# Setup, projection and attention of an adaLN transformer block in one program, with part of the setup moved into the attention

### What does this kernel compute?

```python
# B=2 sequences of S=2048 tokens, width 256, 16 heads of 16, window 128, 8 experts of width 1024
mod = (silu(c) @ wmod).reshape(B, 6, 1, -1)
sa, ca, ga, sb, cb, gb = (mod[:, i] for i in range(6))
ga = (2 * (ga >= 0) - 1) * maximum(abs(ga), 0.25)
gb = (2 * (gb >= 0) - 1) * maximum(abs(gb), 0.25)

def attn(h):   # causal, each query sees itself and the 127 keys before it
    q, k, v = h @ Wq.T, h @ Wk.T, h @ Wv.T        # [B, S, 256] -> 16 heads
    scores = q_chunk . [k_prev_chunk, k_chunk] / 4   # chunks of 128 queries, band mask
    return (softmax(scores) . [v_prev_chunk, v_chunk]) @ Wo.T

def ffn(h):    # one shared expert, and one of 8 by argmax of the logits
    shared = (gelu(h @ w1s) * (h @ w2s)) @ w3s
    e = argmax(h @ Wg)
    return shared + (gelu(h @ W1[e]) * (h @ W2[e])) @ W3[e]

h = layernorm(x) * (1 + ca) + sa
x = x + ga * attn(h)
h = layernorm(x) * (1 + cb) + sb
return x + gb * ffn(h)
```

### What was edited?

Setup, projection and attention become one block, in which each engine goes on from one part to the next without a barrier, and semaphores take the barriers' place. The tokens of tile 0 are loaded ahead of the weights; GpSimd writes most of the constants behind the first rstd. The four rows of the modulation are computed in chunk 0 of the attention, one in each quad, into a PSUM bank that the attention owns, and VectorE bounds both gates in chunk 1, with four instructions each where it had five. The loads for chunks 1 and 2 are issued in the last two tiles of the projection. The zeros of the sorted h rows are stored in 13 smaller pieces, in chunks 3 to 15. The raw Wq, Wk and Wv lie in a buffer that is shared with the experts' weights, and the PSUM tiles of projection and attention are the same banks.

```diff
-def setup(nc, g, dram):
+def setup(nc, g, dram, t):
@@ SyncE, setup
         sp.dma_start(cond[:], ...)
+        load_tokens(sp, g, dram, 0, 0)
         sp.dma_start(wmod[:, :, 0:2 * D], ...)
         for i, w in enumerate(("wq", "wk", "wv")):
...
-                for m in range(2):
-                    load_tokens(sp, g, dram, m, m)
+        load_tokens(sp, g, dram, 1, 1)
+        for m in range(2, 4):
+            sp.wait_ge(g.x_in[m % 2], 16)
+            load_tokens(sp, g, dram, m, m % 2)
         sp.dma_start(wmod[:, :, 2 * D:6 * D], ...)
...
@@ GpSimd: constants for the layernorm and ident first, the rest behind the first rstd
+    def pool_first(pool):
...
+        pool.sem_inc(g.ident_ready, 1)
+
+    def pool_later(pool):
+        order = OwnOrder(pool, pool_own, 6)
+        order(nc.gpsimd.memset(zeros[:], 0.0))
...
+        pool.sem_inc(g.masks_ready, 1)
@@ project
                 for m in range(3):
                     per = find_rstd(m, m % 2, m * per)
+            if m == 0:
+                later(pool)
...
-                for b in range(B):
-                    act.wait_ge(s["rows_done"], b + 1)
-                    nc.scalar.activation(g.gate_a[:, b, :], qk_ps[:, b, 0, 0:D], ACT.Copy)
...
+        act.wait_ge(g.cols_ready, 2)
                 evacuate_h(0, 0, 0)
...
                 per = take_stats(0, 0, 0, 0)
-                take_stats(1, 1, 0, per)
                 normalise(0, 0)
+        columns(dve)
+        take_stats(1, 1, 0, per)
+        weights(dve)
                 take_stats(2, 0, 1, 2 * per)
                 normalise(1, 1)
                 rest_of_h(0, 0)
...
-                pe.wait_ge(g.wmod_rest_in, 16)
-                for b in range(B):
-                    for half in range(2):
-                        for k in range(KD):
-                            last_ins = nc.tensor.matmul(
-                                qk_ps[:, b, half, :], g.cond_wide[:, k, b, :],
-                                g.wmod[:, k, 2 * D + half * 512:2 * D + (half + 1) * 512],
-                                start=(k == 0), stop=(k == KD - 1))
-                    last_ins.then_inc(s["rows_done"], 1)
+        pe.wait_ge(g.ident_ready, 1)
                 transpose_h(0, 0)
-                pe.wait_ge(s["rows_used"], B)
+        pe.wait_ge(g.wqkv_split, 2)
...
-                    if last == STEPS - 3:
+            if last is not None and last >= STEPS - 3:
+                c = last - (STEPS - 3)
+                if c == 0:
                         sp.wait_ge(g.pad_out, 32)
-                        sp.wait_ge(qk_out[0], 16 * 2)
-                        sp.wait_ge(v_out[0], 16 * 2)
-                        load_queries_and_keys(sp, g, dram, 0, 0)
-                        load_values(sp, g, dram, 0, 0)
+                sp.wait_ge(qk_out[c // 2], 16 * 2)
+                sp.wait_ge(v_out[c // 2], 16 * 2)
+                load_queries_and_keys(sp, g, dram, c, c)
+                if c < RING - 1:
+                    load_values(sp, g, dram, c, c)
@@ attend, SyncE
-                for c in range(1, RING):
                     for u in range(2):
-                        stores = 2 if c < RING - 1 else STEPS // 2 + 1
-                        sp.wait_ge(g.qk_out[u], 16 * stores)
-                        sp.wait_ge(g.v_out[u], 16 * stores)
-                    load_queries_and_keys(sp, g, dram, c, c)
-                    if c < RING - 1:
-                        load_values(sp, g, dram, c, c)
+            sp.wait_ge(g.qk_out[u], 16 * (STEPS // 2 + 1))
+            sp.wait_ge(g.v_out[u], 16 * (STEPS // 2 + 1))
...
+        def pad_some(name, i, blocks):
+            sp.dma_start(dram[name][ds(i * 4 * P, blocks * P), :].rearrange("(q p) d -> p q d", p=P),
+                         g.zeros[:, 0:1, 0:D].broadcast_to([P, blocks, D])).then_inc(zero_out, 16)
...
-                    if isinstance(c, int) and c < 2:
-                        pad("h_sorted", D, c)
+            if not isinstance(c, int) and batch == 0 or isinstance(c, int) and c == LOOPED[0][1]:
+                pad_some("h_sorted", c - LOOPED[0][0], 4 if not isinstance(c, int) else 2)
@@ attend, ScalarE
+                if isinstance(c, int) and c == 0:
+                    b, late = divmod(p, 2)
+                    act.wait_ge(s["rows_done"], p + 1)
...   (two Copy out of rows_ps in each quad p of chunk 0)
@@ attend, VectorE
-        def bound_gate(rows, scratch): five steps
+        def bound_gate(rows): four steps
...
-                bound_gate(g.gate_a, g.raw)
-                for b in range(B):
-                    wo_ins = nc.vector.tensor_tensor(wo_gated[:, b], g.wo[:], ...)
...
-                            if isinstance(c, int) and c == CHUNKS + 2:
-                                bound_gate(g.gate_b, probs[:, 0:2].rearrange("p r i t -> p (r i t)"))
-                                gates_order.step(nc.vector.tensor_tensor(g.gate_step[:], ...))
...
+                if isinstance(c, int) and c == 1:
+                    p == 0: wait rows_used, bound_gate(g.gate_a);  p == 1: wo_gated
+                    p == 2: bound_gate(g.gate_b);  p == 3: gate_step
@@ attend, TensorE
+            if isinstance(n, int) and n < 2:
+                pe.wait_ge(p_sems["qk_split"], STEPS + 1 + n)
...
+        def rows_of_modulation(p):
+            b, half = divmod(p, 2)
+            if p == 0:
+                pe.wait_ge(g.wmod_rest_in, 16)
+                pe.wait_ge(g.wo_in, 32)
+            else:
+                pe.wait_ge(s["rows_used"], p)
+            for k in range(KD):
+                ins = nc.tensor.matmul(rows_ps[:], g.cond_wide[:, k, b, :], ...)
+            ins.then_inc(s["rows_done"], 1)
...
+                if isinstance(c, int) and c == 0:
+                    rows_of_modulation(p)
@@ adaln_block: one nc.Block; each engine runs setup_*, project_*, attend_* in turn
```

More of the change, by code:

```diff
@@ L115, in apart_on_pool @@
     return nc.gpsimd.tensor_tensor(g.scrap[:, cell:cell + 1], g.scrap[:, 1:2], g.scrap[:, 1:2], ALU.add)
-def setup(nc, g, dram):
[L120 to L145, removed]
-                for m in range(2):
-                    load_tokens(sp, g, dram, m, m)
[L148 to L170, removed]
-                for b in range(B):
[L172 to L236, removed]
-                    for k in range(KD):
-                        last = nc.tensor.matmul(col_ps[:, n * B:(n + 1) * B], wmod[:, k, n * P:(n + 1) * P],
-                                                cond_silu[:, k, :], start=(k == 0), stop=(k == KD - 1))
-                last.then_inc(col_done, 1)
@@ new lines, in project, with steps, inside, sync @@
+def project(nc, g, dram, t, columns, weights):
+    xn = t.sb("xn", [P, 2, SUB, D])
+    h_t = t.sb("h_t", [P, 2, KD, TILE])
+    h_hi = t.sb("h_hi", [P, 2, KD, TILE], F32R)
+    h_lo = t.sb("h_lo", [P, 2, KD, TILE], F32R)
+    qk, v_rows, qk_out, v_out = g.qk, g.v_rows, g.qk_out, g.v_out
+    v_rest = t.sb("v_rest", [P, SUB, D])
+    stats = t.sb("stats", [P, 2, SUB, 6])
+    mean_var = t.sb("mean_var", [P, 2, SUB, 2])
+    newv = t.sb("newv", [P, 2, SUB])
+    rstd = t.sb("rstd", [P, 2, SUB])
+    newt = t.sb("newt", [P, 2, SUB])
+    h_ps = g.o_ps[:].rearrange("p (k t) -> p k t", k=KD)
+    qk_ps = g.s_ps
+    v_ps = g.pt_ps[:].rearrange("p u (s d) -> p u s d", s=SUB)
+    x_in = g.x_in
+    names = ("var_ready", "rstd_ready", "xn_ready", "h_transposed", "hi_ready", "lo_ready",
+             "qk_done", "v_done", "qk_hi", "qk_split", "v_0", "v_1", "v_rest_ready", "v_split", "dve_own",
+             "pool_own")
+    s = {n: t.sem("p_" + n) for n in names}
+    def steps(eng, body):
+        with eng.Fori(0, STEPS // 2 - 2) as k:
+            for u in range(2):
+                body(2 * k + u, u, k, None)
+        for k in range(STEPS // 2 - 2, STEPS // 2):
+            for u in range(2):
+                body(2 * k + u, u, k, 2 * k + u)
+    def inside(n, ahead):
+        return n is None or n + ahead < STEPS
+    def sync(sp):
+        def body(n, u, k, last):
+            if inside(last, 4):
+                sp.wait_ge(x_in[u], 16 * (k + 2))
+                load_tokens(sp, g, dram, n + 4, u)
+            sp.wait_ge(s["qk_split"], n + 3)
+            sp.dma_start(dram["qk"].rearrange("a (m p) t -> p (a m) t", p=P)[:, :, ds(n * TILE + P, TILE)],
+                         qk[:, u].rearrange("p a m t -> p (a m) t").bitcast(F32)).then_inc(qk_out[u], 16)
+            sp.wait_ge(s["v_split"], n + 3)
+            sp.dma_start(dram["v"][ds(n * TILE + P, TILE), :].rearrange("(s p) c -> p s c", p=P),
+                         v_rows[:, u].rearrange("p s h c -> p s (h c)")).then_inc(v_out[u], 16)
+            if last is not None and last >= STEPS - 3:
+                c = last - (STEPS - 3)
+                if c == 0:
+                    sp.wait_ge(g.pad_out, 32)
+                sp.wait_ge(qk_out[c // 2], 16 * 2)
[3 more added lines that the diff above has]
+                    load_values(sp, g, dram, c, c)
+        steps(sp, body)
+    def pool(pool, later):
```

(195 more changed lines are left out.)

1069 lines of the change are left out of this document (491 added, 578 removed).

### Where does the old version spend its time?

One profiled execution on the slowest core, in us unless ns is written; L12 is line 12 of the kernel. 1 busy time (PEld: TensorE's weight loads), 2 busy tenths in 40 slices (PEclk: granted clock), 3 DMA queues, 4 the chain that ended last, 5 costly groups with the idle time before them and its releaser, 6 DMA issues.

```text
span 1143.4 us, 32433 instructions
## 1 busy us (share of the span) xinstructions
PE 1048.5 (92%) x10824; PEld 964.6 (84%) x10825; DVE 776.9 (68%) x1835; ACT 635.0 (56%) x1638; POOL 518.8 (45%) x1186
## 2 busy tenths in 40 slices
PE   5998799999999999628999999999999999999995
PEld 3887577777777777418999999999999999999995
DVE  2997588888888898575544454455676677576553
ACT  3665488888788888424433343344464455355332
POOL 3665267788788788743432232232213223122101
PEclk9999699999999999758999999999999999999998
DMA  5898999676676677804411111111414442341110
GB/s 164 267 316 292 326 347 263 195 215 190 184 205 195 198 209 225 243 14 148 166 41 46 51 46 46 46 54 33 154 56 157 151 139 81 138 153 56 48 47 28
DMA packets 153315, 169.52 MB, mean 148 GB/s; under 512 B 9632, under 2 KB 142752, under 8 KB 153248
## 3 DMA queue, kind: packets, MB, share of 16 engines
q1 hardware_dynamic: 141728, 129.83, 37.5%
q0 software_dynamic: 11520, 38.84, 9.1%
HBM read 113.56 MB, written 55.08 MB: 147 GB/s over the span
## 4 chain that ended last, share of the span: by engine, by line
PE 53%; DMA 1%; issue 1%; POOL 0%; DVE 0%; ACT 0%; POOLq 0%; DVEq 0%
PE gu_ps L505 11%; PE gu_ps L507 11%; PE gu_ps L506 11%; PE y_ps L1405 6%; PE y_ps L1406 6%; PE y_ps L1407 6%; PE e_h_ps L1377 1%; DMA w_raw<-in_W 1%; POOL out_dram L1240 0%; POOL w_raw L1136 0%; ACT w_hi L1305 0%; DVE gated_y L1356 0%; DVE x_rows L1363 0%; POOL scrap L115 0%; DVE a L1327 0%
## 5 line engine op out<-in xcount | busy, mean ns | idle before, releaser
L505 PE MATMUL gu_ps<-e_h_hi,w_lo 128*128 128x256 f32 x1152 | 321.8, 279 | 5.8 <-DVE a L1327 4.0
L507 PE MATMUL gu_ps<-e_h_hi,w_hi 128*128 128x256 f32 x1152 | 321.2, 279 | 0.0
L506 PE MATMUL gu_ps<-e_h_lo,w_hi 128*128 128x256 f32 x1152 | 320.9, 279 | 0.0
L115 POOL TENSOR_TENSOR scrap<-scrap 128x1 f32<-128x1 f32 x339 | 72.2, 214 | 508.3 <-DVE x_rows L1363 354.9
L1297 ACT ACTIVATE gelu<-gu_ps 128x256 f32<-128x256 f32 x288 | 110.0, 382 | 323.3 <-PE gu_ps L507 322.2
L505 PEld LDWEIGHTS gu_ps<-e_h_hi,w_lo 128*128 128x128 f32 x1152 | 218.6, 190 | 6.9 <-DVE a L1327 4.2
L1327 DVE TENSOR_TENSOR a<-gelu,gu_ps 128x256 f32<-128x256 f32 x288 | 121.0, 420 | 146.6 <-ACT gelu L1297 145.2
L506 PEld LDWEIGHTS gu_ps<-e_h_lo,w_hi 128*128 128x128 f32 x1152 | 218.7, 190 | 0.0
L507 PEld LDWEIGHTS gu_ps<-e_h_hi,w_hi 128*128 128x128 f32 x1152 | 218.5, 190 | 0.0
L1405 PE MATMUL y_ps<-w_hi,a_lo 128*128 128x256 f32 x576 | 162.5, 282 | 0.0
L1406 PE MATMUL y_ps<-w_lo,a_hi 128*128 128x256 f32 x576 | 159.4, 277 | 0.0
(11 more groups left out here) (207 smaller groups left out, 2668.8 us busy)
## 6 DMA issues: line engine op xcount, KB each, us to landing
k_stack<-qk_scratch SPq DMA_DIRECT2D x128, 256.0 KB, 3.7
w_raw<-in_W POOLq DMA_DIRECT2D x24, 1024.0 KB, 7.7
qk_scratch<-qk_hilo SPq DMA_DIRECT2D x16, 1024.0 KB, 4.6
q_stack<-qk_scratch SPq DMA_DIRECT2D x128, 128.0 KB, 3.5
v_win<-v_scratch SPq DMA_DIRECT2D x32, 400.0 KB, 4.9
x_sorted_scratch<-zeros SPq DMA_DIRECT2D x2, 3225.0 KB, 15.4
v_scratch<-v_rows SPq DMA_DIRECT2D x16, 400.0 KB, 2.9
h_sorted_scratch<-zeros SPq DMA_DIRECT2D x2, 3200.0 KB, 14.2
```

The costliest lines, as they stand in the source:

```text
L505: nc.tensor.matmul(out, l_lo, r_hi, start=(i == 0), stop=False)
L506: nc.tensor.matmul(out, l_hi, r_lo, start=False, stop=False)
L507: last = nc.tensor.matmul(out, l_hi, r_hi, start=False, stop=(i == n - 1))
```

### What were the times without the change?

| | before |
|---|---|
| median of 3 executions | 1144.86 us (1140.96 to 1146.79) |
| the profiled execution: time, span | 1145.02 us, 1143.4 us |
| PE, DVE, ACT, POOL busy | 92%, 68%, 56%, 45% |
| mean granted TensorE clock | 0.964 |
| DRAM traffic, mean | 148 GB/s |
| h_sorted_scratch<-zeros | 2 stores, 3200.0 KB each |

### Faster or slower?

The edit saved 0.54% of the run time.

The changed kernel takes 1139.43 us in the median of 8 executions (1136.66 to 1142.03), against 1146.10 us before (8 executions): a ratio of 0.9946, 95% interval 0.9923 to 0.9969. 1132 us was forecast, 13 us less than before; the medians differ by 6.7 us. The profiled execution took 1140.93 us with a span of 1139.2 us, 4.2 us shorter than the span before; what follows is read from these two executions and accounts for the 4.2 us.

The account below looks back on a forecast made before the run. TensorE was taken as the attention's busy engine, with the change acting mostly where it idles: 8 + 8 - 1 + 1 + 2 = 18 us, less 5 us for the half clock, gives 1132 us, range 1122 to 1141.

Parts of the forecast that it names:

- The start, 8 us: Ahead of the first projection tile: with the modulation rows gone, first products start near 17.5 us, about 8 us earlier.
- The half clock at the first tile, 5 us taken off: Ahead of the first tile: TensorE idles several us, so the half clock may move there; 5 us taken off the gain.
- The seam, 8 us: Between projection and attention: TensorE waits 8.79 us at the barrier; scores can follow the last product closely, saving about 8 us.
- The fill, a net loss of 1 us: While the attention fills: about 6 us back from full clock, against rows and extra VectorE work; net about 1 us lost.
- Full clock without the idle gap at the seam, 6 us back: In the attention's fill: without the idle gap ahead of it, TensorE gets the full clock and about 6 us back.
- The rows, half hidden: In the attention's fill: the 9.60 us of modulation rows now stand there, half hidden.
- VectorE's extra work in chunk 1, 2 us: In chunk 1 of the attention: some 2 us more of VectorE work, counted as a loss.
- The zeros, 1 us: Chunks 0 and 1, DMA share 1.05 and 1.04 against 0.69 later: spreading the zeros gives perhaps 1 us.
- The end, 2 us: End of the attention: the expert gate's bounding, which ended last on VectorE at 485.16 us, goes from there, giving 2 us.

### Why was the prediction wrong?

**The main cause.** VectorE's bounding of the two gates, moved into chunk 1 of the attention, cost 6.2 us there where 2 us were forecast, and the barrier at the seam hid a second wait behind it, so that 2.6 us were won where 8 us were forecast. None of the 6 us came that a full clock in the fill was to give back: the clock stood at 0.50 from 110 to 120 us. At the first instruction of the scores the changed kernel was 9.66 us ahead of the one before, at the first sums of chunk 1 only 0.21 us.

In chunk 1 VectorE is busy for 9.76 of 10 us: with the rows ahead of tile 0 in both kernels, putting the gates back where they were took chunk 1 from 15.09 to 8.93 us and the kernel from 1144.44 to 1139.22 us. The rest of what chunks 0 and 1 gave back are the four modulation rows, which lengthen chunk 0: with them back ahead of tile 0 it took 18.2 us instead of 22.6. That price was about the forecast one, and the move paid: with the rows back the kernel took 1144.44 us, a ratio to before of 0.9976 where the change has 0.9946. With the rows in TensorE's wait between projection and attention and the gates back where they were, the kernel took 1129.66 us, a ratio of 0.986 to the kernel before (0.9842 to 0.9878).

**The start, 8 us: right.** The forecast put the first product near 17.5 us, once the modulation rows are gone from in front of it, and it came at 17.43 us instead of 25.86. It is the rows that did it: with them back ahead of tile 0, in one block all the same, the first product came at 27.37 us.

**The half clock at the first tile, 5 us taken off: right in kind, too large.** The forecast feared that the idle time ahead of the first tile would bring the half clock there. The products up to 21.2 us, 18 of them, took mostly 0.41 us instead of 0.28 us; from the first to the last product the projection took 85.40 us where it had taken 83.99 us, 1.4 us more. Of the rows in chunk 0 only the first was slow, 3.59 us against 1.98 us for each of the others. That 3.6 us too much were taken off here made up for part of the misses below, which is luck. The Trainium skill (TensorE: Matmul & The Clock Gate, "What's actually happening") has two levels, "Idle/cold" at 1.2 GHz and "Busy/warm" at 2.4 GHz; the trace agrees as far as the matmuls' times go, 0.41 us behind the pause and 0.28 us later.

**The seam, 8 us: wrong.** The forecast took the whole 8.79 us wait of TensorE for the barrier's; the trace names a sequencer there and no data. Without the barrier 6.16 us of it stayed, and 2.6 us were won. The last piece of the load of k for chunk 0 is issued at 103.10 us and lands 6.1 us later, and TensorE starts at 109.26 us. Before the change the same piece was issued at 110.08 us and landed at 116.5 us, 2.4 us ahead of the first scores, which is about what the barrier alone had cost; in the kernel with the rows ahead of tile 0 the profile names that load as what ended a wait of 6.59 us. With the loads issued one tile earlier the scores started 1.46 us behind the last product, and then TensorE waited 5.66 us for the last tile to leave its PSUM bank, since ScalarE could empty that bank only behind the store of the third tile from the end, and SyncE had issued that store behind those loads; the kernel took 1141.54 us, no less. Behind the barrier stood a second limit, SyncE's queue of loads and stores with the DMA share at 1.08, and neither of the two orders that were tried gets past it.

**The fill, a net loss of 1 us: wrong, and the largest miss.** From the first scores to the first sums of chunk 1 the lead shrank by 9.45 us. The forecast had three terms here. Full clock without the idle gap at the seam, 6 us back: the gap stayed and so did the clock of 0.50, from 110 to 120 us. Even with the gap filled by the rows, and the clock at 1.00 across it, the clock fell again from 110 to 130 us (0.72 and 0.77) and chunk 0 took 17.3 us, against 18.2 us with the rows ahead of tile 0, the gap open and the half clock from the first scores on; a full clock wasn't to be had by closing the gap. What else holds chunk 0 at 17 us wasn't isolated. The rows, half hidden: right, 4.4 us of 9.5. VectorE's extra work in chunk 1, 2 us: 6.2 us. The forecast gave no source for its 2 us. Ahead of chunk 0 the attention's gate had cost almost nothing, as chunk 0 took 18.4 us with it and 18.2 without; in chunk 1 nearly all of the 6.9 us of gate work counted (3.0 us for the attention's gate from 134.47 us, 1.28 for the gated Wo, 2.2 for the experts' gate, 0.42 for its step), because VectorE was the engine that the others waited for.

**The zeros, 1 us: wrong, they are worth nothing that was measured.** With the zeros back in chunks 0 and 1 the DMA share from 140 to 150 us was 1.10 instead of 0.39, chunk 1 took 14.97 us in both, and the kernel took 1137.67 us, a ratio to before of 0.9924 (0.9899 to 0.995). The forecast also misread its rows: it put the full DMA engines from 119 to 140 us down to the zeros, but the first store of zeros was issued at 138.34 us. Here the loads ran far enough ahead of their use that the full DMA engines behind them cost nothing.

**The end, 2 us: right in kind, somewhat large.** The bounding of the experts' gate left the end of the attention. Between the store of the h rows of chunk 26 and the first load of the experts the lead grows by 1.15 us; with the gates put back where they were, this stretch got longer again by 1.72 us in the kernel with the rows ahead of tile 0 and by 1.01 us in the one with the rows at the seam.

What is left of the 4.2 us between the two profiled executions, 1.4 us in chunks 2 to 29 and 1.5 us in the experts, wasn't isolated. In the experts from 515 to 700 us the granted clock was 0.97 before and 1.00 after, in one profiled execution of each.

### What carries over to other kernels?

Taking a barrier away pays only down to the next limit behind it: before giving its wait to the sum, look when the data of the next stage is issued and lands, and what stands in front of it in the queue. Work that is moved is priced where it lands: the attention's gate and the gated Wo, 4.3 us of VectorE work, cost 0.2 us while the attention filled, and together with the experts' gate they cost 6.2 us one chunk later; the four modulation rows put off the scores by only 0.6 us when they stood in a wait for a load, and cost 4.4 us a few microseconds later. A lead table by the same instruction in two traces shows in a few rows where a gain was given back.

### What did the runs show of the hardware?

The granted clock of a stretch wasn't enough at the start of this program: from 17 to 22 us it stands at 1.00, while the matmuls of the form 128x256 f32 up to 21.2 us take 0.41 us, as they do behind 510 us where it is granted 0.50, and not the 0.28 us of the full clock. The time of one matmul shows which level it had.

A clock of half speed came without a long wait too: in the kernel with the rows at the seam TensorE was busy for 8.75 of 10 us from 110 to 120 us, with no wait over 1.3 us from 110 to 126 us, and matmuls of the form 128x512 bf16 went from 0.39 to 0.61 us at 114.42 us.

The issue of one load on SyncE's queue took 0.61 us while there was room, and up to 1.91 us when the stores of the last tiles stood in front (106.88 us). In the kernel before, the load issued next behind each 3.2 MB store of zeros took 5.53 us (140.82 us) and 8.15 us (153.50 us), and yet none of TensorE's waits from 138 to 200 us was ended by a load.
